# A two-layer graph kernel: the maxima over gathered rows are taken half a step later, and three groups of VectorE operations are dropped

## The chip, the cores and the metric

The kernel runs on one core of a Trainium2 chip. The core has five engines that work side by side and meet at semaphores: TensorE (PE in the profile; its weight loads are PEld), VectorE (DVE), ScalarE (ACT), GpSimd (POOL) and SyncE (SP), whose work here is to issue transfers. Sixteen DMA engines move data between HBM and SBUF. The metric is the device time of one execution in microseconds (us); lower is better.

## What is computed

The input is a batch of 8 graphs with 2,048 nodes of 256 features and a 0/1 adjacency matrix. Two layers follow each other, each on a layer-normed, rectified copy of its input, and each added to its input.

```python
# layer 0: the first 25 neighbours of a node, elementwise maximum of their rows
h = maximum(layernorm(x), 0)
idx = first 25 neighbours by node number           # top_k of -arange where adj != 0
agg = h[idx].max(axis=neighbour)                   # 0 joins in where the degree is <= 25
x = x + relu(concat(h, agg) @ W0 + b0)

# layer 1: graph attention with 4 heads of 64 columns
h = maximum(layernorm(x), 0)
hp = h @ W1[head]
w = leaky_relu(e_src[i] + e_dst[j], 0.01) where adj[i, j] == 1, else -1e9
out = relu(softmax(w) @ hp + bias) + hp
out = (out - mean(out)) / sqrt(var(out) + 1e-6) * gamma + beta    # per node and head
x = x + concat over heads(out)
```

## The kernel before

**Tiles and units.** Layer 0 goes by tiles of 128 nodes: 16 tiles (NT) a graph, 128 tiles in all. Layer 1 goes by units: one unit is one graph, one quarter of its nodes (512 rows) and one head, so that there are 128 units too. A step of the kernel does a part of several tiles and a part of up to three units. It has 16 slots (s = 0 to 15). Each engine has one program, written out by hand: for every step j and slot s a list of conditions says what this engine issues there. The order on an engine is that order and nothing else; engines meet only at semaphores.

**Layer 0, one tile.** With i = j + 1, ACT turns half a row of the adjacency into a mask at s = 3 and 7 of step i = k of tile k, PE transposes the mask, and packs it into keys (`group_bytes`, s = 13). In the next step (i = k + 1) VectorE finds the first 25 neighbours out of the keys in 21 pieces (`first_neighbours`, two pieces a slot from s = 0 to s = 10); the last one writes `idx` (L577). GpSimd waits for `idx` and issues 25 indirect gathers (L524), one for each neighbour, of 128 rows of 1 KB each, in two groups (`GROUPS`): 12 into `gath0`, then 13 into `gath1`. Each group has one buffer. Before GpSimd starts a group of tile k it waits until VectorE has taken both halves of the maximum (`red_ok`) of the same group of tile k-1. In step i = k + 2, `take_max` (L591) reduces a group in two halves of 128 columns: group 0 at s = 5 and 6, group 1 at s = 13 and 14 (`MAXES`), and `whole_max` joins the two at s = 15 into `agg` (L596). In step i = k + 3 PE turns `agg` (s = 1) and multiplies (`dense0`, s = 5), VectorE adds and norms (`residual_norm`, s = 7 to 12), ACT normalises, and PE projects to the four heads (s = 13 to 15). `idx` has two buffers, `hx` (which holds the tile's input) four.

**Layer 1, one unit.** For each of the 16 source tiles of a unit, ACT makes a 0/1 pattern `rb` (L1100), VectorE joins it with the mask to `gt` (L709, one a slot), and PE multiplies `gt` with the values (L953, into `acc`); `macc` (L969) is the same with the whole mask. In the next step `unit_rows` on VectorE combines them: `graw` = `acc` times `eA` (L728), `f0` = `mraw` minus `acc` (L732), times `eA1` (L735), plus `graw` (L737), then divided by its last column, plus bias, rectified, plus the input (L749). ACT sums each row (`row_sums`, L1105, s = 10), VectorE makes minus the mean of that (L758, piece 9, s = 12), ACT squares and takes the root (`row_squares`, s = 13), and in the step after that VectorE scales, adds and finishes (pieces 10 to 14). The exponentials `eA` and `eA1` are made by ACT once a graph out of `tmpn` and `tmpp`.

**Which step does what.** With all of layer 0 in steps -1 to 130, the graph's factors are made at j = 18, 34, ... (`FACTORS`), its 16 value tiles at j = 19 and 20, 35 and 36, ... (`VALUES`), and units begin at j = 20 (`EDGES`); the last unit's rows end at j = 149. So there are some 20 steps of layer 0 alone, 110 of both, and 20 of layer 1 alone. In the first 14 steps the normed table rows of all eight graphs are made too, two quarters of a graph a step (`norm_quarter`): SP loads `x`, VectorE takes statistics (L627, L635, L640), ACT normalises, SP stores.

**The check.** A fast path is only valid where every node has a neighbour, the adjacency holds 0 and 1 alone, and the exponents stay in range. `degmin` (L583, once a tile) keeps the least largest candidate for this; `whole_checks` folds it into `good` after the last tile, and does a check of the sums in `chk` once a graph.

Of the kernel before, what the change touches and what calls it, by code (L numbers as in the profile page):

```python
# [19 lines left out]
ALU = mybir.AluOpType  # L20
# [7 lines left out]
P = 128  # L28
# [18 lines left out]
RANGE = 60.0  # L47
Q = 4
# [5 lines left out]
FACTORS, VALUES, EDGES = NT + 2, NT + 3, NT + 4  # L54
# [40 lines left out]
def graph_layers(nc, x, adj, w0, b0, w1, a_src, a_dst, bias1, gamma1, beta1, c_ident, c_bits, c_base, c_bit, c_ofs, out):  # L95
    with ExitStack() as ctx:
# [66 lines left out]
        degmin = sb("degmin", [P, 1])  # L163
# [33 lines left out]
        tmpp = sb("tmpp", [P, NT, H])  # L197
        negd = sb("negd", [P, NT, H])
        eBB = sb("eBB", [P, NT, H, 2])
        eA = [sb(f"eA_{i}", [P, NT, H]) for i in range(2)]  # L200
        eA1 = [sb(f"eA1_{i}", [P, NT, H]) for i in range(2)]
# [17 lines left out]
        msum = sb("msum", [P, Q])  # L219
# [47 lines left out]
        msum_ok, negm_ok, sq2_ok, nm2_ok, app_ok = (sem("msum_ok"), sem("negm_ok"), sem("sq2_ok"),  # L267
# [79 lines left out]
        def whole_run(block):  # L347

            @block.sync
            def _(sp):  # L350
# [115 lines left out]
                for j in STEPS:  # L466
                    i = j + 1
                    for s in range(NT):
# [14 lines left out]
                        if s == 0 and tile_at(i - 4) is not None:  # L483
                            store_projected(i - 4)
# [15 lines left out]
                        if s == 7 and tile_at(i - 3) is not None:  # L500
                            store_x1(i - 3)
# [28 lines left out]
            def _(dve):  # L530
# [5 lines left out]
                def first_neighbours(k, piece):  # L536
# [107 lines left out]
                def factors(b, piece):  # L644
# [16 lines left out]
                    elif piece == 2:  # L661
# [4 lines left out]
                        free(dve, exp_ok, 4 * b)  # L666
# [14 lines left out]
                def values(n, piece):  # L681
# [4 lines left out]
                    if piece == 0:  # L686
# [3 lines left out]
                        dve.wait_ge(exp_ok, 4 * (n // NT + 1))  # L690
# [28 lines left out]
                def unit_rows(u, piece):  # L719
# [5 lines left out]
                    if piece == 0:  # L725

                        dve.wait_ge(gt_used, (u + 1) * NT)
                        rows.done(v.tensor_tensor(halves(graw[:]), gs[:, :, :, 0:E + 1], halves(each(eA[b % 2][:, t4, h], E + 1)),  # L728
# [4 lines left out]
                    elif piece == 2:  # L733
                        dve.wait_ge(acc_used, u + 1)
                        rows.done(v.tensor_tensor(f0[:], f0[:], each(eA1[b % 2][:, t4, h], E + 1), ALU.mult))  # L735
                    elif piece == 3:
                        rows.done(v.tensor_tensor(f0[:], f0[:], graw[:], ALU.add))  # L737
                    elif piece == 4:
# [641 lines left out]
```

## Time and profile before

| | |
|---|---|
| median of 3 runs | 5020.77 us (5017.56 to 5023.78) |
| the profiled execution's own time | 5026.68 us |
| its span | 5022.5 us |
| busy, DVE | 4116.7 us (82%) |
| busy, PE / POOL / ACT | 3457.1 (69%) / 3131.2 (62%) / 2925.7 us (58%) |
| moved by DMA | 901.29 MB, 179 GB/s in the mean |

The profile is of one execution, 0.12% above the median. Its busy times leave out instructions that only issue, branch or wait. GpSimd's busy share counts the gathers alone, without some 0.3 us between one and the next, which the profile calls "issue". The chain that ended last covers only the last microsecond, the closing check behind a barrier, and tells nothing of the 5 ms before. So the reading goes by waits and by stretches of the span.

### The profile page before, as it was taken

Reading aid. Unit: us, or ns where it says so; the run is one execution under the profiler, and the core shown is the slowest. Engines: PE = TensorE matmul, PEld = TensorE weight load, DVE = VectorE, ACT = ScalarE, POOL = GpSimd, SP = SyncE. Lnnn points to the kernel's source line nnn. Section 1 sums busy time; section 2 is a strip of 40 time slices with the busy share of each in tenths; the row PEclk is TensorE's granted clock in tenths of the full one; section 3 lists DMA queues with packets and bytes.
Section 4 is the critical chain, followed back from the end, with each engine's and each line's share of the span. In section 5 each row is a group of like instructions: output and inputs, shape, how many; then the busy total and the mean of one; then the engine's idle time right before and its main releaser. Section 6 shows DMA issues by size and latency. Waiting matters only on the chain. (4 is left out here: it accounts for less than half of the span.)

```text
span 5022.5 us, 142022 instructions
## 1 busy us (share of the span) xinstructions
PE 3457.1 (69%) x56348; PEld 3093.5 (62%) x56348; DVE 4116.7 (82%) x9952; ACT 2925.7 (58%) x7058; POOL 3131.2 (62%) x3204
## 2 busy tenths in 40 slices
PE   1223336777687777778587776777577776887898
PEld 0112126766576766677477766677577765776798
DVE  4666678888988889888988889888988888888666
ACT  3323225666666666666666666666666666665776
POOL 3556676776577766777677766767667766776000
PEclk9555558999799988999799987999799987988899
DMA  6677667777677776787677776777667776776221
GB/s 186 191 195 197 188 194 183 192 205 194 162 187 194 198 194 176 202 201 192 159 198 196 202 194 176 198 189 197 171 183 195 201 195 181 190 200 148 69 74 32
DMA packets 427900, 901.29 MB, mean 179 GB/s; under 512 B 77401, under 2 KB 242914, under 8 KB 427234
## 3 DMA queue, kind: packets, MB, share of 16 engines
q0 software_dynamic: 153600, 419.64, 39.3%
q1 hardware_dynamic: 273634, 472.57, 28.6%
q8 instruction: 444, 7.27, 0.6%
q14 instruction: 222, 1.82, 0.1%
HBM read 757.15 MB, written 134.75 MB: 178 GB/s over the span
## 5 line engine op out<-in xcount | busy, mean ns | idle before, releaser
L524 POOL DMA_INDIRECT gath<-table,idx x3200 | 3131.0, 978 | 1492.9 <-issue 944.4
L1100 ACT ACTIVATE rb<-srcb,kd 128x512 bf16<-128x512 f32 x2048 | 1430.5, 717 | 1237.5 <-DVE gt L709 1213.8
L953 PE MATMUL acc<-val,gt 128*128 128x130 bf16 x24576 | 1784.0, 234 | 143.7 <-DVE gt L709 128.9
L591 DVE TENSOR_REDUCE part<-gath 128x128 f32<-128x1536 f32 (+1 forms) x512 | 1478.3, 2888 | 386.1 <-DMA gath<-table,idx 371.1
L953 PEld LDWEIGHTS acc<-val,gt 128*128 128x128 bf16 x24576 | 1629.0, 105 | 243.0 <-DVE gt L709 160.4
L709 DVE TENSOR_TENSOR gt<-rb,maskq 128x512 bf16<-128x512 bf16 x2048 | 850.4, 418 | 101.8 <-ACT rb L1100 51.4
L969 PE MATMUL macc<-val,maskq 128*128 128x65 bf16 x24576 | 863.2, 196 | 35.6 <-issue 32.3
L969 PEld LDWEIGHTS macc<-val,maskq 128*128 128x128 bf16 x24576 | 827.1, 99 | 39.3 <-issue 39.1
L887 PE MATMUL tps<-identb,mask_h 128*128 128x128 bf16 x2048 | 181.5, 240 | 419.0 <-ACT mask_h L1021 418.6
L887 PEld LDWEIGHTS tps<-identb,mask_h 128*128 128x128 bf16 x2048 | 140.1, 108 | 449.0 <-ACT mask_h L1021 435.4
L876 PE MATMUL cps<-ident,hx 128*128 128x128 f32 x256 | 68.8, 361 | 338.2 <-ACT eT L1054 221.0
L1031 ACT ACTIVATE mT<-tps,minus 128x1024 bf16<-128x1024 bf16 x256 | 281.3, 1099 | 31.0 <-PE tps L887 30.9
L925 PE MATMUL cps<-r,h1T 128*128 128x264 f32 x512 | 187.4, 498 | 161.0 <-ACT h1T L1045 160.1
L917 PE MATMUL cps<-ident,h 128*128 128x128 f32 x256 | 64.7, 339 | 328.1 <-ACT h L1041 327.1
L1021 ACT ACTIVATE mask_h<-adj_h,minus 128x1024 bf16<-128x1024 int32 x256 | 290.4, 1135 | 0.0
L897 PE MATMUL kps<-w_sb,hT 128*128 128x256 f32 x1024 | 286.4, 428 | 0.8 <-ACT hT L1013 0.7
L1086 ACT CAST val<-flat 128x520 bf16<-128x520 f32 x256 | 157.3, 619 | 206.4 <-DVE flat L695 162.9
L876 PEld LDWEIGHTS cps<-ident,hx 128*128 128x128 f32 x256 | 31.6, 173 | 361.8 <-DVE agg L596 342.1
L917 PEld LDWEIGHTS cps<-ident,h 128*128 128x128 f32 x256 | 28.7, 157 | 338.1 <-ACT h L1041 337.8
L925 PEld LDWEIGHTS cps<-r,h1T 128*128 128x128 f32 x512 | 107.9, 234 | 203.1 <-ACT h1T L1045 189.0
L897 PEld LDWEIGHTS kps<-w_sb,hT 128*128 128x128 f32 x1024 | 207.5, 213 | 31.9 <-ACT hT L1013 1.6
L553 DVE MAX8 k<-key 128x8 f32<-128x256 f32 x512 | 214.9, 420 | 1.2
(134 smaller groups left out, 3911.1 us busy)
## 6 DMA issues: line engine op xcount, KB each, us to landing
adj_h<-adj SPq DMA_DIRECT2D x256, 512.0 KB
maskT_d<-mT SPq DMA_DIRECT2D x128, 512.0 KB
maskq<-maskT_d SPq DMA_DIRECT2D x128, 512.0 KB
gath<-table,idx POOLq DMA_INDIRECT x3200
srcb<-src_d SPq DMA_DIRECT2D x128, 256.0 KB
hp_d<-hps SPq DMA_DIRECT2D x128, 130.0 KB
hpl<-hp_d SPq DMA_DIRECT2D x128, 130.0 KB, 4.5
hq<-hp_d SPq DMA_DIRECT2D x32, 520.0 KB
```

The lines of the kernel that those rows point to most:

```text
L524: pool.indirect_dma_start(out=gath[g][:, i, :], out_offset=None, in_=table[0:(b + 1) * ROWS], in_offset=bass.IndirectOffsetOnAxis(ap=idx[k ...
L553: top.done(v.max(eight, key[:]))
L591: v.tensor_reduce(part[:, g, c], gath[g][:, :, c].rearrange("p s c -> p c s"), AX_X, ALU.max)\
L709: v.tensor_tensor(gt[n % D][:].rearrange("p (t r) -> p t r", t=Q), rb[n % DR][:].rearrange("p (t r) -> p t r", t=Q), maskq[q % 2][:, :, jt ...
L887: ins = turn(tps[:, i * P:(i + 1) * P], mask_h[hf][:, i * P:(i + 1) * P], identb[:])
L897: mm(o, hT[:, i, :], w0_sb[:, i, :], start=(i == 0), stop=False)
L925: mm(cps[:, 0:W1N], h1T[:, i, :], r1[:, i, :], start=(i == 0), stop=(i == 1))
L953: ins = mm(o, gt[n % D][:, t * P:(t + 1) * P], val[:, jt * H + h, part, :], start=(jt == 0 and part == 0 and t % 2 == 0), stop=(jt == NT - ...
L969: ins = mm(macc[:, t * w:(t + 1) * w], maskq[q % 2][:, t, jt, :], val[:, jt * H + h, part, E + 1:V], start=(t == 0 and jt == 0 and part == ...
L1021: a.activation(mask_h[hf][:], adj_h[hf][:], ACT.Square, bias=minus1[:, 0:1], scale=4.0, accum_out=chk[k // NT % 2][:, 0, m % (2 * NT):m % ...
L1031: a.activation(mT[k % 2][:, hf * (NT // 2):(hf + 1) * (NT // 2), :].rearrange("p t r -> p (t r)"), tps[:], ACT.Sign, bias=minus1[:, 0:1], ...
L1100: a.activation(rb[n % DR][:], srcb[h % 2][:], ACT.Relu, bias=kd[b % 2][:, jt, h:h + 1], scale=BIG).then_inc(relu_ok, 1)
```

## The change

It has five parts.

1. `MAXES`: group 0 of a tile is reduced at s = 13 and 14 of step i = k + 2 (it was s = 5 and 6), group 1 at s = 5 and 6 of step i = k + 3 (it was s = 13 and 14 of step k + 2), and `whole_max` follows at s = 7 of that step.
2. With it, all that comes after the maximum in layer 0 moves by one step (`DENSE` = 4 where 3 stood), and so do factors, values and units: units begin at j = 21, and there is one step more.
3. `eA` and `eA1` become one factor, `ratio` = exp(0.99 x), with x held between -70 and 70. Numerator and denominator of the softmax are both divided by `eA1`; so one multiplication of a unit (L735) goes, and in the factors one operation on VectorE and one exponential on ACT. The pieces of `unit_rows` behind it move up by one.
4. `row_sums` scales by -1/64 itself and accumulates into `negm`, so that L758 goes (in the last 16 units VectorE still does it).
5. `degmin` goes. `whole_checks` works the same condition out of `chk` once a graph with four small operations. A wait for VectorE's own earlier `idx` write is put ahead of the four `max` on `cand`.

```diff
-FACTORS, VALUES, EDGES = NT + 2, NT + 3, NT + 4
+DENSE = 4
+FACTORS, VALUES, EDGES = NT + DENSE - 1, NT + DENSE, NT + DENSE + 1
...
-                        if s == 7 and tile_at(i - 3) is not None:
-                            store_x1(i - 3)
+                        if s == 7 and tile_at(i - DENSE) is not None:
+                            store_x1(i - DENSE)
...
                         else:
+                            free(dve, idx_ok, k)
                             top.done(v.max(eight, cand[:]))
...
-                        if k == 0:
-                            top.done(v.tensor_copy(degmin[:], c32[:, 0:1]))
-                        else:
-                            top.done(v.tensor_tensor(degmin[:], degmin[:], c32[:, 0:1], ALU.min))
...
-                        link(v.tensor_scalar(tmpp[:], tmpn[:], 0.0, None, ALU.max))
-                        v.tensor_scalar(tmpn[:], tmpn[:], 0.0, None, ALU.min).then_inc(exp_in, 1)
+                        v.tensor_scalar(tmpn[:], tmpn[:], -FAR, FAR, ALU.max, ALU.min).then_inc(exp_in, 1)
...
-                        rows.done(v.tensor_tensor(f0[:], f0[:], each(eA1[b % 2][:, t4, h], E + 1), ALU.mult))
-                    elif piece == 3:
                         rows.done(v.tensor_tensor(f0[:], f0[:], graw[:], ALU.add))
...
                         if tail:
                             dve.wait_ge(hq_used, u + 1)
-                            link(v.tensor_reduce(msum[:], f1[:], AX_X, ALU.add))
-                        else:
-
-                            dve.wait_ge(msum_ok, (u + 1) * Q)
-                        v.tensor_scalar(negm[:], msum[:], -1.0 / E, None, ALU.mult).then_inc(negm_ok, 1)
+                            link(v.tensor_reduce(negm[:], f1[:], AX_X, ALU.add))
+                            v.tensor_scalar(negm[:], negm[:], -1.0 / E, None, ALU.mult).then_inc(negm_ok, Q)
...
-                ROWS_AT = {4: (0, 1), 5: (2, 3), 6: (4, 5), 7: (6, 7), 8: (8, None), 12: (9, None)}
+                ROWS_AT = {4: (0, 1), 5: (2, 3), 6: (4, 5), 7: (6, 7), 12: (8, None)}
...
-                MAXES = {5: (0, 0), 6: (0, 1), 13: (1, 0), 14: (1, 1)}
+                MAXES = {13: (0, 0, 0), 14: (0, 0, 1), 5: (1, 1, 0), 6: (1, 1, 1)}
...
+                    both = chk[b % 2][:, 0, :].rearrange("p (k f) -> p k f", f=2)
+                    link(v.tensor_tensor(deg[:], both[:, :, 0], both[:, :, 1], ALU.add))
+                    link(v.tensor_reduce(gtmp[:, 0:1], deg[:], AX_X, ALU.min))
+                    link(v.tensor_scalar(gtmp[:, 0:1], gtmp[:, 0:1], float(N), None, ALU.is_gt))
+                    link(v.tensor_tensor(good[:, 1:2], good[:, 1:2], gtmp[:, 0:1], ALU.min))
...
-                        if tile_at(i - 2) is not None and s in MAXES:
-                            take_max(i - 2, *MAXES[s])
-                        if tile_at(i - 2) is not None and s == 15:
-                            whole_max(i - 2)
+                        late, g, half = MAXES.get(s, (None, None, None))
+                        if late is not None and tile_at(i - 2 - late) is not None:
+                            take_max(i - 2 - late, g, half)
+                        if s == 7 and tile_at(i - 3) is not None:
+                            whole_max(i - 3)
...
-                        if s == 1 and tile_at(i - 3) is not None:
-                            turn_activations(i - 3)
+                        if s == 1 and tile_at(i - DENSE) is not None:
+                            turn_activations(i - DENSE)
...
-                        a.activation(eA[b % 2][:], tmpn[:], ACT.Exp, scale=1.0 - SLOPE).then_inc(exp_ok, 1)
-                        a.activation(eA1[b % 2][:], tmpp[:], ACT.Exp, scale=SLOPE - 1.0).then_inc(exp_ok, 1)
+                        a.activation(ratio[b % 2][:], tmpn[:], ACT.Exp, scale=1.0 - SLOPE).then_inc(exp_ok, 1)
...
-                        a.activation(f0[:, t, 0:E], f1[:, t, :], ACT.Identity, accum_out=msum[:, t:t + 1]).then_inc(msum_ok, 1)
+                        a.activation(f0[:, t, 0:E], f1[:, t, :], ACT.Identity, scale=-1.0 / E,
+                                     accum_out=negm[:, t:t + 1]).then_inc(negm_ok, 1)
...
-                    act.wait_ge(negm_ok, u + 1)
+                    act.wait_ge(negm_ok, (u + 1) * Q)
```

The order of VectorE's instructions in the stretch of both layers, from the write of `idx` at s = 10 to the maxima at s = 13 and 14, before. A row is line, operation, output and inputs, and the semaphores waited for; `g_in0` to `g_in11` are the landings of group 0, `g_in12` to `g_in24` those of group 1.

```order
L577 TENSOR_SCALAR idx<-c 128x25 [waits dve_c]
L583 TENSOR_TENSOR degmin<-degmin,c 128x1
L709 TENSOR_TENSOR gt<-rb,maskq 128x512 [waits gt_used,relu_ok]
L614 RECIPROCAL rs<-rs 128x1 [waits root1_ok]
L709 TENSOR_TENSOR gt<-rb,maskq 128x512 [waits gt_used,relu_ok]
L758 TENSOR_SCALAR negm<-msum 128x4 [waits msum_ok,dve_c]
L617 SCALAR_TENSOR_TENSOR rs<-mv,rs 128x1 [waits dve_c]
L709 TENSOR_TENSOR gt<-rb,maskq 128x512 [waits gt_used,relu_ok]
L591 TENSOR_REDUCE part<-gath 128x128 [waits g_in19,g_in18,g_in20,g_in17,g_in21,g_in16,g_in22,g_in15,g_in23,g_in14,g_in24,g_in13,g_in12]
L709 TENSOR_TENSOR gt<-rb,maskq 128x512 [waits gt_used,relu_ok]
L591 TENSOR_REDUCE part<-gath 128x128
```

The same place after (lines of the changed kernel; L703 is the join that was L709, L586 the maximum that was L591).

```order
L577 TENSOR_SCALAR idx<-c 128x25 [waits dve_c]
L703 TENSOR_TENSOR gt<-rb,maskq 128x512 [waits gt_used,relu_ok]
L609 RECIPROCAL rs<-rs 128x1 [waits root1_ok]
L703 TENSOR_TENSOR gt<-rb,maskq 128x512 [waits gt_used,relu_ok]
L612 SCALAR_TENSOR_TENSOR rs<-mv,rs 128x1 [waits dve_c]
L703 TENSOR_TENSOR gt<-rb,maskq 128x512 [waits gt_used,relu_ok]
L586 TENSOR_REDUCE part<-gath 128x128 [waits g_in6,g_in7,g_in5,g_in8,g_in4,g_in9,g_in3,g_in10,g_in2,g_in11,g_in1,g_in0]
L703 TENSOR_TENSOR gt<-rb,maskq 128x512 [waits gt_used,relu_ok]
L586 TENSOR_REDUCE part<-gath 128x128
```

`degmin` and `negm` are gone, and the maximum at s = 13 waits for group 0 of the tile before, where it waited for group 1 of it.

The same engine at s = 4 to 6, before.

```order
L558 TENSOR_SCALAR b<-ki 128x25 [waits dve_c]
L559 TENSOR_TENSOR an<-ki,bitc 128x200
L735 TENSOR_TENSOR f<-f,eA_0 128x260 [waits acc_used,dve_c]
L775 TENSOR_TENSOR f<-f,beta_b 128x256 [waits dve_c]
L562 TENSOR_TENSOR cand<-b,ofsc 128x200 [waits dve_c]
L737 TENSOR_TENSOR f<-f,graw 128x260 [waits dve_c]
L591 TENSOR_REDUCE part<-gath 128x128 [waits g_in6,g_in7,g_in5,g_in8,g_in4,g_in9,g_in3,g_in10,g_in2,g_in11,g_in1,g_in0]
```

And after.

```order
L557 TENSOR_SCALAR b<-ki 128x25 [waits dve_c]
L558 TENSOR_TENSOR an<-ki,bitc 128x200
L729 TENSOR_TENSOR f<-f,graw 128x260 [waits acc_used,dve_c]
L766 TENSOR_TENSOR f<-f,beta_b 128x256 [waits dve_c]
L561 TENSOR_TENSOR cand<-b,ofsc 128x200 [waits dve_c]
L732 TENSOR_SCALAR rden<-f 128x4 [waits dve_c]
L586 TENSOR_REDUCE part<-gath 128x128 [waits g_in19,g_in18,g_in20,g_in17,g_in21,g_in16,g_in22,g_in15,g_in23,g_in14,g_in24,g_in13,g_in12]
```

The multiplication by `eA1` is gone, the row work stands one piece further on, and the maximum at s = 5 waits for group 1 of the tile two before (in step i it is tile i-3), where it waited for group 0 of tile i-2.

## Rows read from the trace of the kernel before

**Rows 1.** The page: busy us of each engine, its share, its instructions.

```profile
PE 3457.1 (69%) x56348; PEld 3093.5 (62%) x56348; DVE 4116.7 (82%) x9952; ACT 2925.7 (58%) x7058; POOL 3131.2 (62%) x3204
```

**Rows 2.** Waits, whole span: engine, line, releaser: us in total, times, longest.

```profile
POOL gath L524 <- DVE idx L577: 542.4, 112, 65.5
DVE part L591 <- DMA gath<-table,idx: 371.1, 110, 12.1
...
DVE st L627 <- DMA x<-x: 170.3, 30, 9.5
```

**Rows 3.** Timeline of POOL: start us, us, engine, line, operation [idle before].

```profile
2010.66 0.95 POOL L524 DMA_INDIRECT gath<-table,idx  x1 [0.30 <-issue]
2012.91 0.95 POOL L524 DMA_INDIRECT gath<-table,idx  x1 [1.30 <-DVE idx L577]
...
2043.17 0.95 POOL L524 DMA_INDIRECT gath<-table,idx  x1 [0.30 <-issue]
```

**Rows 4.** Timeline of DVE in the same stretch.

```profile
2012.46 0.17 DVE L577 TENSOR_SCALAR idx<-c 128x25 uint32<-128x25 f32 x1
2012.55 0.15 DVE L583 TENSOR_TENSOR degmin<-degmin,c 128x1 f32<-128x1 f32 x1
2012.61 0.42 DVE L709 TENSOR_TENSOR gt<-rb,maskq 128x512 bf16<-128x512 bf16 x1
...
2014.57 0.17 DVE L758 TENSOR_SCALAR negm<-msum 128x4 f32<-128x4 f32 x1 [0.52 <-ACT f L1105]
2014.65 0.15 DVE L617 SCALAR_TENSOR_TENSOR rs<-mv,rs 128x1 f32<-128x1 f32 x1
...
2017.26 2.99 DVE L591 TENSOR_REDUCE part<-gath 128x128 f32<-128x1664 f32 x1 [2.12 <-DMA gath<-table,idx]
...
2031.51 0.42 DVE L735 TENSOR_TENSOR f<-f,eA 128x260 f32<-128x260 f32 x1
2031.97 0.43 DVE L775 TENSOR_TENSOR f<-f,beta_b 128x256 f32<-128x256 f32 x1
...
2033.00 2.82 DVE L591 TENSOR_REDUCE part<-gath 128x128 f32<-128x1536 f32 x1
...
2037.30 2.81 DVE L591 TENSOR_REDUCE part<-gath 128x128 f32<-128x1536 f32 x1
...
2044.97 0.17 DVE L577 TENSOR_SCALAR idx<-c 128x25 uint32<-128x25 f32 x1
...
2050.33 2.98 DVE L591 TENSOR_REDUCE part<-gath 128x128 f32<-128x1664 f32 x1 [2.69 <-DMA gath<-table,idx]
```

**Rows 5.** Windows, seven even stretches of 82 steps: us, busy us (instructions).

```profile
sum 2750.90, PE 2155.37 PEld 1944.83 DVE 2393.42 ACT 1732.42 POOL 1973.91; mean PE 307.91 PEld 277.83 DVE 341.92 ACT 247.49 POOL 281.99
```

**Rows 6.** Waits in one of these stretches, 12 steps, 1980.2 to 2380.0 us.

```profile
POOL gath L524 <- issue: 88.2, 287, 1.1
DVE part L591 <- DMA gath<-table,idx: 33.9, 14, 7.1
POOL gath L524 <- DVE idx L577: 26.0, 11, 4.1
```

**Rows 7.** Windows, six times each: factor step; two value steps; step behind.

```profile
sum 236.50, PE 151.17 PEld 134.78 DVE 193.74 ACT 141.47 POOL 144.74; mean PE 25.20 PEld 22.46 DVE 32.29 ACT 23.58 POOL 24.12
sum 559.60, PE 319.79 PEld 277.11 DVE 526.33 ACT 363.86 POOL 334.99; mean PE 53.30 PEld 46.19 DVE 87.72 ACT 60.64 POOL 55.83
sum 209.40, PE 206.38 PEld 196.50 DVE 177.04 ACT 129.62 POOL 143.75; mean PE 34.40 PEld 32.75 DVE 29.51 ACT 21.60 POOL 23.96
```

**Rows 8.** Waits of DVE in 12 steps of layer 0 alone, 97.3 to 559.0.

```profile
DVE st L627 <- DMA x<-x: 136.8, 24, 9.5
...
DVE part L591 <- DMA gath<-table,idx: 21.4, 5, 9.1
...
DVE part L591 <- issue: 5.8, 19, 0.8
```

**Rows 9.** Windows, 13 units at the end, behind the last gather.

```profile
4765.00:4986.10 221.10, 221.10 (x4996) 220.79 (x4994) 150.21 (x442) 159.96 (x339) 0.00 (x0) 1.00 0.19 58
```

More of the change, by code:

```diff
@@ L162, in graph_layers @@
         gtmp = sb("gtmp", [P, H])
-        degmin = sb("degmin", [P, 1])
+        deg = sb("deg", [P, NT])
         chk = [sb(f"chk{i}", [P, 2, 2 * NT]) for i in range(2)]
@@ L196, in graph_layers @@
         tmpn = sb("tmpn", [P, NT, H])
-        tmpp = sb("tmpp", [P, NT, H])
         negd = sb("negd", [P, NT, H])
         eBB = sb("eBB", [P, NT, H, 2])
-        eA = [sb(f"eA_{i}", [P, NT, H]) for i in range(2)]
-        eA1 = [sb(f"eA1_{i}", [P, NT, H]) for i in range(2)]
+        ratio = [sb(f"ratio{i}", [P, NT, H]) for i in range(2)]
         flat = sb("flat", [P, 3 * H * V])
@@ L482, in _ @@
                             sp.dma_start(table_g[:, N, :], zero_b).then_inc(zero_out, 16)
-                        if s == 0 and tile_at(i - 4) is not None:
-                            store_projected(i - 4)
+                        if s == 0 and tile_at(i - DENSE - 1) is not None:
+                            store_projected(i - DENSE - 1)
                         if value_at(j, s, -3) is not None:
@@ L727, in unit_rows @@
                         dve.wait_ge(gt_used, (u + 1) * NT)
-                        rows.done(v.tensor_tensor(halves(graw[:]), gs[:, :, :, 0:E + 1], halves(each(eA[b % 2][:, t4, h], E + 1)),
+                        rows.done(v.tensor_tensor(halves(graw[:]), gs[:, :, :, 0:E + 1], halves(each(ratio[b % 2][:, t4, h], E + 1)),
                                                   ALU.mult))
@@ L994, in _ @@
                             group_bytes(i)
-                        if s == 13 and tile_at(i - 3) is not None:
-                            turn_h1(i - 3)
-                        if s == 15 and tile_at(i - 3) is not None:
-                            project1(i - 3)
+                        if s == 13 and tile_at(i - DENSE) is not None:
+                            turn_h1(i - DENSE)
+                        if s == 15 and tile_at(i - DENSE) is not None:
+                            project1(i - DENSE)
                         u, t = masked_at(j, s)
@@ L1135, in _ @@
                         u0, u1, u2 = (unit_at(j - EDGES - d) for d in range(3))
-                        if s == 0 and tile_at(i - 4) is not None:
-                            projected_out(i - 4)
+                        if s == 0 and tile_at(i - DENSE - 1) is not None:
+                            projected_out(i - DENSE - 1)
                         if s in (3, 7) and tile_at(i) is not None:
                             make_mask(i, s // 7)
-                        if s == 3 and tile_at(i - 3) is not None:
-                            activations_out(i - 3)
+                        if s == 3 and tile_at(i - DENSE) is not None:
+                            activations_out(i - DENSE)
                         if s in (6, 10) and tile_at(i) is not None:
@@ L1146, in _ @@
                             factors(b, s - 9)
-                        if s == 10 and tile_at(i - 3) is not None:
-                            root1(i - 3)
+                        if s == 10 and tile_at(i - DENSE) is not None:
+                            root1(i - DENSE)
                         if s == 10 and u1 is not None and u1 < UNITS - NQ * H:
@@ L1152, in _ @@
                             row_squares(u1)
-                        if s == 12 and tile_at(i - 3) is not None:
-                            normalise(i - 3)
-                        if s == 14 and tile_at(i - 3) is not None:
-                            h1_out(i - 3)
+                        if s == 12 and tile_at(i - DENSE) is not None:
+                            normalise(i - DENSE)
+                        if s == 14 and tile_at(i - DENSE) is not None:
+                            h1_out(i - DENSE)
                         u = masked_out_at(j, s)
```

42 lines of the change are left out of this document (19 added, 23 removed).

## The prediction

> **What bounds the kernel now.** I read the busy shares first [rows 1]: no engine is full over the span, VectorE comes nearest with 82%. So the limit is either different from stretch to stretch or a ring of waits. The chain that ended last says nothing here, so the list of waits came next [rows 2]. GpSimd waits 542.4 us for VectorE's `idx`, and VectorE waits 371.1 us for GpSimd's gathers. Two engines that wait for each other, neither of them full, make a ring; the timeline shows it.
>
> One tile's gathers: `idx` is written at 2012.46 [rows 4], the first gather starts at 2012.91, the last one of 25 at 2043.17 and ends at 2044.12 [rows 3]. VectorE can start that tile's group 1 maximum only at 2050.33, after 2.69 us of waiting [rows 4]; so the last gather landed 6.2 us after its issue ended. From the same maximum of the tile before (2017.26) VectorE needs until 2044.97 to reach the next `idx` [rows 4]: 27.7 us. The ring is `idx` of tile k, gathers of k, maximum of group 1 of k, `idx` of k+2: 0.45 + 31.2 + 6.2 + 27.7 = 65.6 us for two steps, 32.8 us a step.
>
> Against it stand what each engine needs alone. I cut seven stretches, each of even steps with both layers, 82 steps together [rows 5]: 2750.9 / 82 = 33.55 us a step. GpSimd: 1973.9 us of gathers plus 82 x 25 gaps of 0.307 us (88.2 / 287 in [rows 6]), 2603 us, or 31.75 a step. VectorE is busy for 2393.4 / 82 = 29.2 us; its idle time is 4.36 us a step, of which gathers make 33.9 / 12 = 2.83 in the stretch of [rows 6], so some 1.5 are other waits and its own pace is 30.7. PE is busy 26.3 us. So the ring costs 1.8 us over GpSimd's own pace, and that is bounded by nothing but where the maxima stand.
>
> **The change part by part.**
>
> *The maxima.* After the change group 0 of a tile is taken at s = 13 of the step after its `idx`, group 1 at s = 5 of the step behind that. Both stand half a step later, so the ring through `idx` gets 16 us more and is out of the way. What replaces it are the rings of the two buffers, which were slack: GpSimd may only start a group when VectorE has taken the same group of the tile before. Since `idx` of the new tile (s = 10) now comes ahead of the maximum of group 0 (s = 13, 14), GpSimd's first gather waits for that maximum and no longer for `idx`. Group 0: 0.45 us from VectorE to GpSimd, 12 gathers (12 x 1.27 - 0.3 = 14.9), landing, two halves with a join between (2.82 + 0.33 + 2.81 = 6.0): 21.4 us plus landing. Group 1: 0.45 + 16.2 + landing + 7.6, since between its halves stand six other operations (2033.00 to 2040.11 for group 0 at that place now [rows 4], 7.1, plus 0.35 for the longer reductions and 0.15 for what is moved in front): 24.3 us plus landing. Below 31.75 us both leave GpSimd as the limit; group 1 allows 7.5 us of landing. The rows show 6.2 and, for the tile before (last gather end 2011.61, maximum 2017.26), 5.65. The longest wait in 14 is 7.1 us where the mean is 2.4 [rows 6], so single landings reach 10 us. I take one tile in six 1 us too late: 0.17 us a step. The ends are 0 (landings as shown) and 1 us (all near 8.5). So the 82 steps come down from 33.55 to 31.92: **134 us off**, bounds 80 and 148.
>
> *The dropped operations* count only where VectorE is the limit. L735 took 0.46 us (2031.51 to the next start at 2031.97), `degmin` 0.06 to 0.15, L758 0.08 plus 0.52 of waiting for ACT [rows 4]: 1.1 us a step. In the even steps it is cover, VectorE's pace goes to 29.6 where GpSimd's is 31.75, and it is worth nothing there. The step of a graph's factors [rows 7] took 39.4 us with 32.3 of VectorE; without the wait for gathers it needs 32.3 + 1.5 - 1.1 = 32.7, still above GpSimd: **40 us off** in six. The two value steps take 93.3 us, VectorE busy for 87.7, GpSimd far below: VectorE is the limit and 2 x 1.1 us go each time, **13 us off** in six. The step behind is PE's: 34.4 of 34.9 us busy [rows 7]; **nothing** goes there.
>
> *The added work.* The four operations of `whole_checks`, at 0.15 us like L617 [rows 4], come once a graph in an even step, under VectorE's new 2 us of idle time. The wait put ahead of the four `max` is for a write of the step before; between 0 and 0.1 us a step, under the same cover. One exponential less for ACT, once a graph, and a scale in `row_sums`, which has the same form, are nothing. If the cover is gone (VectorE the limit everywhere), all this costs at most 82 x 0.1 + 8 x 0.6 = 13 us.
>
> *Layer 0 alone.* In 12 steps of 461.7 us VectorE waits 136.8 us for `x` and 27.2 for gathers [rows 8]. The second part goes; some of it comes back as a longer wait for `x`, whose load is sent when ACT has normed the quarter before, that is partly behind these same maxima. Bounds 0 and 29 (13 steps); I take the middle, **17 us off**. For the steps around the first graph's factors I book nothing.
>
> *One step more.* Everything behind the maximum moves by a step on PE, ACT, VectorE and SP's queue alike (`store_x1`, `store_projected`, the loads of `x1`, `hq`, `src`), so the order among them stays; PE loses its wait for `agg`. `hx` has four buffers and is freed one step later, and its load at s = 12 needs what was done at s = 12 of the step before: no wait. But when the last gather is done there is one unit more to go, at PE's pace: 221.1 us for 13 units, PE full [rows 9]: **17 us on**, up to 22 where the last maxima stand beside it.
>
> Sum: -134 - 40 - 13 - 17 + 17 = -187 us. On the profiled execution's own 5026.7 us (span 5022.5, 4.2 around it) that is 4840 us. This execution lay 5.9 us above the median of the runs, so I predict 4834 us against 5020.8, 3.7% less.
>
> **A rule against it.** Landings of 5.65 and 6.2 us carry the argument [rows 3, 4]. The Trainium skill, DMA: Bandwidth & Descriptors, section "Anatomy of one DMA — SWDGE (gpsimd) path", puts a transfer from GpSimd's queue at about 2.0 us plus its bytes over 436 GB/s, which for 128 KB is an estimate of 2.3 us. By that rule the ring would be 61.7 us for two steps, 30.8 a step, GpSimd's 31.75 would already be the limit and the 134 us would not be there. The trace doesn't agree: 6.2 us from issue to use, with SP's loads and stores running beside.
>
> **The rivals.**
>
> *A smaller gain: another engine stops the even steps short of GpSimd's pace.* PE works in order and waits for ACT several times a step; in the step behind the values it reached 34.4 us of work in 34.9 [rows 7], so it can be filled. With 26.3 us of work [rows 5] it becomes the limit above 31.9 if over 5.6 us of its waits are real round trips. If even steps stop at 32.7, 82 x 0.85 = 70 us remain of the 134: 4898 us. For it: PE's order. Against it: PE idles 7.2 us a step now [rows 5], and the turn that waits for `agg` right at the start of a step gets half a step of slack.
>
> *The ring was not the limit.* If VectorE's waits for gathers only pass on a delay that GpSimd has anyway, the even steps stay at 33.55; what is left is 6 x 1.1 + 13 off and 17 on: 5018 us. The rule of the page above leads here too. Against it: GpSimd idles 26.0 us for `idx` in the same 12 steps [rows 6], so it isn't full.
>
> *Slower: the buffer of group 1 becomes the clock.* The place is GpSimd's wait for the maximum at s = 6. Its ring is 24.3 us plus landing. At 9.25 us of landing in all tiles it gives 33.55, no gain in even steps; with gains of 53 in the factor and value steps left, it loses from about 9.9 us on. Landings would have to move there because gathers now end among SP's loads at s = 4 to 12. At 11 us: 35.3 a step, 82 x 1.75 = 144 on, 40 + 13 less: 5110 us. For it: waits of 7.1 us show that some landings are near it. Against it: both shown are near 6, and with GpSimd as clock group 1 ends its issue some 11 us after the maximum at s = 13 starts, ahead of s = 4, where SP sends less.
>
> *The change doesn't do what it says* (the order is as it was): excluded by the two places in the section on the change.
>
> **How the numbers follow.** Forecast 0.78, smaller gain 0.12, ring not the limit 0.03, slower by the buffer 0.05; the rest, 0.02, is a gain above my bounds. The forecast's own bounds: 80 to 148 in the even steps, 30 to 42 and 10 to 16 in the others, 0 to 29 at the start, 10 to 22 for the step more: 4796 to 4923 us if all fell to one end, which is not likely above, while GpSimd's own pace (31.75 with some slow gathers in it) may fall a little, which the bounds leave out. The range takes in the smaller-gain case and leaves 1 in 10 on each side: **4780 to 4905 us**. A difference of 0.2% (10 us) is about what a measurement of this kernel can tell from none. Faster by more: 0.92; same: 0.03; slower: 0.05.
>
> **What the profile after would show.** Right: in even steps some 31.9 us between two writes of `idx`, GpSimd without a wait for `idx` and hardly one for `part`, VectorE idle 2 us a step before the maxima, factor steps near 33 us, value steps 92 a pair, the step behind still 35, units at the end at 17.0. Wrong: GpSimd waiting for `part` in most tiles (the buffer), PE full in even steps, landings of group 1 over 7.5 us, or the first 13 steps as long as before.

## The result, and the profile after

The changed kernel takes 5169.05 us (median of 4 runs, 5166.92 to 5173.76) where the kernel before, on the same chip, takes 5022.27: a ratio of 1.029, 95% interval 1.0274 to 1.0307. I had forecast 4834 us, 3.7% less. It is 2.9% slower. The profiled execution has a span of 5163.1 us, 140.6 more than before.

The busy times of the page, as in [rows 1]:

```profile
PE 3485.3 (68%) x56348; PEld 3114.4 (60%) x56348; DVE 4057.1 (79%) x9606; ACT 2904.5 (56%) x7050; POOL 3245.9 (63%) x3204
```

VectorE does 60 us less, which is the dropped work. GpSimd is busy for 115 us more with the same 3,200 gathers. The waits over the whole span, as in [rows 2]:

```profile
POOL gath L523 <- DVE part L586: 516.4, 192, 13.0
DVE part L586 <- DMA gath<-table,idx: 460.9, 99, 11.0
DVE st L622 <- DMA x<-x: 231.9, 30, 14.2
POOL gath L523 <- DVE idx L577: 69.4, 5, 68.2
```

GpSimd's wait for `idx` is gone (68.2 of the 69.4 us are one wait, for the first tile), as forecast. In its place stands a wait for `part`, the maxima, 516.4 us. VectorE's wait for gathers did not fall, it rose by 90 us. One ring was opened and another closed.

The timeline shows the new ring. GpSimd first (columns as in [rows 3]); 2162.32 is the first gather of group 1 of a tile, 2178.75 its last, then come the 12 of group 0 of the next tile up to 2194.20:

```profile
2162.32 0.94 POOL L523 DMA_INDIRECT gath<-table,idx  x1 [2.36 <-DVE part L586]
2163.57 1.92 POOL L523 DMA_INDIRECT gath<-table,idx  x1 [0.30 <-issue]
...
2178.75 0.95 POOL L523 DMA_INDIRECT gath<-table,idx  x1 [0.31 <-issue]
...
2194.20 0.95 POOL L523 DMA_INDIRECT gath<-table,idx  x1 [0.30 <-issue]
2199.57 0.94 POOL L523 DMA_INDIRECT gath<-table,idx  x1 [4.42 <-DVE part L586]
```

And VectorE's maxima of group 1 in the same stretch (the second half of one tile, both halves of the next):

```profile
2159.06 2.99 DVE L586 TENSOR_REDUCE part<-gath 128x128 f32<-128x1664 f32 x1
...
2191.68 2.94 DVE L586 TENSOR_REDUCE part<-gath 128x128 f32<-128x1664 f32 x1 [7.79 <-DMA gath<-table,idx]
...
2196.29 3.01 DVE L586 TENSOR_REDUCE part<-gath 128x128 f32<-128x1664 f32 x1
```

The maximum ends at 2162.05, and 0.27 us later the gathers start. Their last issue ends at 2179.70. VectorE stands for 7.79 us until 2191.68, so the last one landed some 12 us after its issue. The two halves end at 2199.30, and 0.27 us later the next gathers start: 37.25 us a round. Over all even steps I took the same parts out of the trace, tile by tile: the maximum starts within 0.3 us of the landing in all tiles but one (79% before the change), and GpSimd's next gather of group 1 starts within 0.6 us of the maximum's end in 65% of them (2% before). In the mean the ring is 0.27 + 17.2 (issue) + 8.56 (landing) + 0.12 + 7.65 (maximum) = 33.8 us. In the tiles that are left GpSimd comes later; with its mean start of 0.65 us behind the maximum, in place of 0.27, the sum is 34.2 us.

By stretches, in the windows of [rows 5] and [rows 7] (even steps, 81 of them here; factor step, two value steps and step behind, six of each):

```profile
sum 2767.30, PE 2156.78 PEld 1944.16 DVE 2324.95 ACT 1695.81 POOL 2043.29; mean PE 308.11 PEld 277.74 DVE 332.14 ACT 242.26 POOL 291.90
sum 217.60, PE 137.66 PEld 122.38 DVE 189.34 ACT 137.42 POOL 162.20; mean PE 22.94 PEld 20.40 DVE 31.56 ACT 22.90 POOL 27.03
sum 571.70, PE 315.69 PEld 275.33 DVE 519.69 ACT 364.35 POOL 340.57; mean PE 52.61 PEld 45.89 DVE 86.62 ACT 60.73 POOL 56.76
sum 247.60, PE 216.25 PEld 204.34 DVE 174.97 ACT 129.50 POOL 147.12; mean PE 36.04 PEld 34.06 DVE 29.16 ACT 21.58 POOL 24.52
```

An even step takes 34.16 us (33.55 before), about 50 us in all. The six factor steps give 19 us back, the value steps cost 12, the steps behind 38. The first unit starts at 830.2 us where it was 770.3, that is 60 more, and from the start of unit 107, about where the gathers end, to the last instruction it is 4 less. Together some 137 of the 140.6 us.

In the 12 steps of layer 0 alone (91.9 to 589.6 us, 36 us longer than in [rows 8]) two waits stand out:

```profile
DVE st L622 <- DMA x<-x: 195.8, 24, 14.2
...
POOL gath L523 <- DVE part L586: 126.6, 21, 12.4
```

VectorE's waits for gathers are gone there, and the waits for `x` are 59 us longer than in [rows 8].

### The profile page after: what moved, and what is told of

Read it like the earlier page. It is cut to its first block and busy times, and to the rows that moved or that the text cites. A ratio compares the mean times of both kernels' runs of the same rounds, so it can differ in the third digit from the quotient of the medians.

```text
span 5163.1 us, 142317 instructions
## 1 busy us (share of the span) xinstructions
PE 3485.3 (68%) x56348; PEld 3114.4 (60%) x56348; DVE 4057.1 (79%) x9606; ACT 2904.5 (56%) x7050; POOL 3245.9 (63%) x3204
## 3 DMA queue, kind: packets, MB, share of 16 engines
q1 hardware_dynamic: 273634, 472.57, 27.9%
## 5 line engine op out<-in xcount | busy, mean ns | idle before, releaser
L523 POOL DMA_INDIRECT gath<-table,idx x3200 | 3245.7, 1014 | 1504.9 <-issue 919.1
L1090 ACT ACTIVATE rb<-srcb,kd 128x512 bf16<-128x512 f32 x2048 | 1412.8, 715 | 1250.9 <-DVE gt L703 1236.0
L944 PE MATMUL acc<-val,gt 128*128 128x130 bf16 x24576 | 1730.1, 230 | 388.9 <-DVE gt L703 385.6
L944 PEld LDWEIGHTS acc<-val,gt 128*128 128x128 bf16 x24576 | 1571.2, 103 | 482.5 <-DVE gt L703 434.0
L586 DVE TENSOR_REDUCE part<-gath 128x128 f32<-128x1536 f32 (+1 forms) x512 | 1475.5, 2883 | 484.9 <-DMA gath<-table,idx 460.9
L960 PE MATMUL macc<-val,maskq 128*128 128x65 bf16 x24576 | 928.5, 201 | 77.1 <-issue 73.4
L703 DVE TENSOR_TENSOR gt<-rb,maskq 128x512 bf16<-128x512 bf16 x2048 | 846.5, 421 | 151.2 <-PE acc L944 91.9
L960 PEld LDWEIGHTS macc<-val,maskq 128*128 128x128 bf16 x24576 | 894.3, 103 | 81.6 <-issue 81.5
L878 PE MATMUL tps<-identb,mask_h 128*128 128x128 bf16 x2048 | 209.2, 264 | 525.6 <-ACT mask_h L1012 525.6
L878 PEld LDWEIGHTS tps<-identb,mask_h 128*128 128x128 bf16 x2048 | 157.1, 118 | 573.7 <-ACT mask_h L1012 559.5
L622 DVE BATCH_NORM_STATS2 st<-x 128x6 f32<-128x256 f32 x128 | 45.0, 414 | 232.0 <-DMA x<-x 231.9
L574 DVE MAX8 c<-cand 128x8 f32<-128x200 f32 x512 | 185.0, 361 | 1.1
```

Of the source, the lines that this page charges most:

```text
L523: pool.indirect_dma_start(out=gath[g][:, i, :], out_offset=None, in_=table[0:(b + 1) * ROWS], in_offset=bass.IndirectOffsetOnAxis(ap=idx[k ...
L586: v.tensor_reduce(part[:, g, c], gath[g][:, :, c].rearrange("p s c -> p c s"), AX_X, ALU.max)\
L703: v.tensor_tensor(gt[n % D][:].rearrange("p (t r) -> p t r", t=Q), rb[n % DR][:].rearrange("p (t r) -> p t r", t=Q), maskq[q % 2][:, :, jt ...
L878: ins = turn(tps[:, i * P:(i + 1) * P], mask_h[hf][:, i * P:(i + 1) * P], identb[:])
L944: ins = mm(o, gt[n % D][:, t * P:(t + 1) * P], val[:, jt * H + h, part, :], start=(jt == 0 and part == 0 and t % 2 == 0), stop=(jt == NT - ...
L960: ins = mm(macc[:, t * w:(t + 1) * w], maskq[q % 2][:, t, jt, :], val[:, jt * H + h, part, E + 1:V], start=(t == 0 and jt == 0 and part == ...
```

## A look at the landings

Why does group 1 land so late and group 0 not? I measured, for each gather, when its last part landed, and took the distance from one landing to the next (means over tiles 20 to 127, worked out from the trace's landing events):

```
us between landings             gathers 2 to 7   gathers 19 to 24   landing of group 1, median (p90)
before                               0.71             1.83              6.4 ( 8.7)
after                                0.64             1.94              8.1 (11.0)
```

GpSimd issues one every 1.27 us. The late gathers land more slowly than they are issued, before and after, so a queue builds up behind them. What is different about them is the data. A node has 16 neighbours in the mean (2,048 times 0.0078125 in the reference's input) and there are 25 slots. A slot without a neighbour gets the index N, the row of zeros. By that distribution some nine in ten of the reads in gathers 19 to 24 are of one and the same row of 1 KB, and next to none in gathers 2 to 7.

## The experiments

Theory A: reads of that one row are slow, they set the landing of group 1, and the change put that landing on a ring. Rival B: the landings are late because SP's loads run at that time. Rival C: the ring of group 1 is not the limit; VectorE's own work and waits are. Ratios are to the kernel before, run on the same chip as the kernel in question (5042.7 us for three of the runs, 5052.0 for four, 5045.95 for the two that ran once).

**The empty slots spread.** An empty slot takes the node's first neighbour again. Rows are rectified, so the maximum is the same.

```diff
-v.tensor_scalar(idx[k % 2][:], c32[:, 0:S], -1.0, float(k // NT * ROWS + N), ALU.mult, ALU.add)\
+top.done(v.scalar_tensor_tensor(pad[:], c32[:, 0:S], 0.0, c32[:, 0:1].to_broadcast([P, S]),
+                                ALU.is_equal, ALU.mult))
+top.ready()
+top.done(v.tensor_tensor(pad[:], pad[:], c32[:, 0:S], ALU.add))
+top.ready()
+v.tensor_scalar(idx[k % 2][:], pad[:], -1.0, float(k // NT * ROWS + N), ALU.mult, ALU.add)\
```

> The changed kernel, but an empty neighbour slot takes the node's first neighbour again and not the row of zeros (the maximum is the same, as rows are rectified); two small VectorE operations a tile more, some 0.3 us. A node has 16 neighbours in the mean and there are 25 slots, so that nearly all 128 rows of a late gather are one and the same row of 1 KB. Theory 'one row': this makes the late gathers slow (in both traces gathers 19 to 24 land 1.6 to 2.1 us apart, gathers 2 to 7 some 0.6 us), and the landing of group 1 (median 8.05 us) falls to some 2 us; the ring of group 1 comes to 17 + 2 + 7.6 us, and the even steps fall from 34.2 to between 30 and 32 us: 4900 to 4990 us. Theory 'SP's loads': the late gathers are slow because the loads of the adjacency and the masks go through the same engines; landing stays near 8 us and the time rises with the two operations, 5160 to 5210 us.

Measured: 4828.87 us, ratio 0.9583 (0.9564 to 0.9601), faster than both kernels and than I expected (4900 to 4990). Gathers 19 to 24 land 1.47 us apart, the landing of group 1 falls to 3.8 us (expected: 2). The waits over the whole span, and the even windows:

```profile
DVE part L592 <- DMA gath<-table,idx: 251.7, 114, 8.2
POOL gath L524 <- DVE part L592: 203.8, 71, 12.1
```

```profile
sum 2583.30, PE 2082.77 PEld 1872.90 DVE 2355.96 ACT 1694.16 POOL 1970.08; mean PE 297.54 PEld 267.56 DVE 336.57 ACT 242.02 POOL 281.44
```

31.89 us a step. In 12 of these steps (1898.3 to 2281.6 us) GpSimd waits for nothing but itself:

```profile
POOL gath L524 <- issue: 90.2, 296, 0.3
...
POOL gath L524 <- DVE part L592: 0.9, 3, 0.3
```

So the row is the larger part of the late landing: SP's queue moves the same 472.57 MB as before. And GpSimd's own pace is the limit that I had forecast for the changed kernel (31.92 us a step and 3.7% off in all; here 31.89 and 4.2%).

B is not out with it, since the landing is 3.8 us and not 2. In 12 tiles of layer 0 alone of this run I set each gather's landing, counted from the end of GpSimd's instruction, against what SP's queue moved from its issue until 2 us after that end. With under 5 GB/s the median landing is 1.8 us, with over 200 GB/s it is 5.2 us; the kernel before with spread slots (below) gives the same two figures. The rows read are distinct in both. So SP's transfers are a second part of the landing, as far as they can be read from a trace; no run here changes them.

**The ring made shorter, the row kept.** 15 gathers in group 0, 10 in group 1.

```diff
-GROUPS = (range(0, 12), range(12, S))
+GROUPS = (range(0, 15), range(15, S))
```

> The changed kernel with 15 gathers in group 0 and 10 in group 1 (12 and 13 before). Theory 'the ring of group 1': issue falls from 17.3 to 13 us and the maximum from 7.6 to 5.9 us, the landing may rise by 2 us; ring some 29 to 31 us, so the even steps fall from 34.2 to about 32 us, where GpSimd's 25 gathers in a row (31.8 us) are the limit: 4970 to 5060 us. Rival 'not the ring, VectorE's own work and its waits spread over the step': the sum of both maxima is as before, 5155 to 5185 us.

Measured: 4998.87 us, ratio 0.9911 (0.9890 to 0.9932), within the expectation for the ring, against 1.029. C falls, since the sum of both maxima is as before. The even windows and the steps behind:

```profile
sum 2643.30, PE 2122.41 PEld 1913.40 DVE 2324.30 ACT 1697.37 POOL 1996.61; mean PE 303.20 PEld 273.34 DVE 332.04 ACT 242.48 POOL 285.23
sum 263.20, PE 220.37 PEld 207.52 DVE 174.65 ACT 130.16 POOL 144.86; mean PE 36.73 PEld 34.59 DVE 29.11 ACT 21.69 POOL 24.14
```

32.63 us an even step. The steps behind the values stay long, 43.9 us; the ring of group 1 in the even steps is not what makes them so.

**The slow gathers in the other group.** Group 0 takes the late neighbours, group 1 the early ones.

```diff
-GROUPS = (range(0, 12), range(12, S))
+GROUPS = (range(13, S), range(0, 13))
```

> The changed kernel, zero row and all, but group 0 takes the late neighbours 13 to 24 (12 gathers) and group 1 the early ones 0 to 12 (13 gathers). As many slow gathers, in the other group. Theory 'the landing of group 1 stands on its ring': its gathers are now the fast ones, landing some 2 to 4 us instead of 8; group 0's slow ones have the time that VectorE leaves them; even steps fall from 34.2 to 32 or 33 us: 4860 to 5000 us. Rival 'the slow gathers cost the same wherever they stand, since they fill the queue': group 0's ring takes 12 gathers at some 1.9 us, 23 us, and 7 us of maximum beside the time that it waits for group 1's issue; even steps stay at 34 us or more, 5120 us or over.

Measured: 4884.74 us, ratio 0.9674 (0.9650 to 0.9699). The reads of the one row are all still there; only their place changed. The landing of group 1 is 4.0 us, that of group 0 rises from 1.9 to 6.3, which costs little, since group 0's ring has room: 0.3 + 15 + 6.3 + 5.8 = 27 us. The even windows:

```profile
sum 2622.20, PE 2096.19 PEld 1885.21 DVE 2329.52 ACT 1696.36 POOL 2006.34; mean PE 299.46 PEld 269.32 DVE 332.79 ACT 242.34 POOL 286.62
```

32.37 us a step. The other losses go as well: the first unit starts at 742 us (830 after), VectorE's wait for `x` in the 12 steps of layer 0 alone (95.2 to 508.7 us) falls to this,

```profile
DVE st L622 <- DMA x<-x: 111.3, 24, 7.8
```

and the steps behind take 36.8 us. So the long start and the long step behind hang on where the slow gathers stand, too.

**The row by itself.** Every gather at the row of zeros:

```diff
-v.tensor_scalar(idx[k % 2][:], c32[:, 0:S], -1.0, float(k // NT * ROWS + N), ALU.mult, ALU.add)\
+v.tensor_scalar(idx[k % 2][:], c32[:, 0:S], 0.0, float(k // NT * ROWS + N), ALU.mult, ALU.add)\
```

> The changed kernel with every gather of every tile at the row of zeros (the maximum of layer 0 is left out by that: it is zero everywhere; all the work is done). It measures the one row by itself: if 128 reads of one row take some 1.9 to 2.1 us a gather, as the late gathers of the traces suggest, all 25 land that far apart, a tile takes 48 to 52 us, and the kernel some 6300 to 7200 us. If the late gathers were slow for another reason (their place behind 19 others, SP's loads at that time), the early ones stay at 0.6 to 1.3 us and the time stays under 5400 us.

Measured in one run: 7093.79 us. All gathers but the first of group 1 land 1.7 to 2.4 us apart, gathers 2 to 7 at 1.90, where they stood at 0.64. The even windows give 49.0 us a step:

```profile
sum 3971.50, PE 2377.59 PEld 2159.72 DVE 2340.31 ACT 1707.67 POOL 2072.27; mean PE 339.66 PEld 308.53 DVE 334.33 ACT 243.95 POOL 296.04
```

**Four rows for one.** As in the first experiment, but an empty slot takes row N, N-1, N-2 or N-3: `away` holds 0, 1, 2 and 3 in the four quarters of the partitions.

```diff
-c32[:, 0:1].to_broadcast([P, S])
+away[:, 0:1].to_broadcast([P, S])
```

> The changed kernel with empty slots spread over four rows only: partitions 0 to 31 take the row of zeros, 32 to 63 the row ahead of it, and so on (three of the four hold a node's values, so the maximum of layer 0 isn't the reference's; all the work is done). The four lie side by side in 4 KB. Theory 'many reads of one row at once': 32 reads of a row in place of 128 take most of the delay away; late gathers land 1.2 to 1.5 us apart, 4830 to 4950 us. Rival 'few rows, one small stretch of HBM': the gaps stay at 1.7 to 2.1 us, 5050 us or more.

Measured in one run: 4830.26 us, where it was 4828.87 with every empty slot spread. The gaps of gathers 19 to 24 are 1.45 us. So it is the many reads of one row, not the small stretch of HBM. The page's line for the gathers' queue (packets, MB, share of 16 engines' span) of the changed kernel, of this one and of the one with the single row:

```profile
q0 software_dynamic: 153600, 419.64, 41.4%
```

```profile
q0 software_dynamic: 153600, 419.64, 29.6%
```

```profile
q0 software_dynamic: 153600, 419.64, 64.8%
```

The same packets and bytes: 0.67, 0.45 and 1.44 us of all 16 engines for one gather (share times span by 3,200).

**What the move is worth without the row.** The kernel before, with the empty slots spread as above; and the same with the three groups of operations out.

> The kernel before, with the empty slots spread as in the changed kernel that took 4829 us; operations and maxima as before. It tells whether the move of the maxima is worth anything once the landings are short. Theory 'the move pays then': here GpSimd still waits for idx of the next tile while VectorE waits for group 1, so the even steps stay between 32.5 and 33.5 us; 4880 to 4980 us. Rival 'the one row was all of it': with landings of 2 to 4 us GpSimd issues without a pause here too (25 times 1.29 us = 32.3 us a step) and the step more is saved, 4780 to 4840 us.

> The same with the three groups of operations out: only the move of the maxima and the step more part it from the changed kernel with spread slots (4829 us). Against the kernel before with spread slots: nothing in the even steps if GpSimd is their limit, some 5 to 25 us in the factor and value steps, where VectorE or PE end last. If the gathers were what hid the dropped operations, it is 30 us or more.

Measured: 4926.51 us (0.9764, 0.9743 to 0.9786) and 4917.98 us (0.9734, 0.9718 to 0.9751). With the maxima moved it was 4828.87 (0.9583). By the ratios (0.9583 over 0.9734 = 0.984) the move of the maxima with its step more is worth 1.6%, some 80 us, once the landings are short, so the rival that the row was all of it falls. The even windows of the first of the two give 33.0 us a step, the second gives the same, and with the maxima moved it was 31.89:

```profile
sum 2704.90, PE 2131.64 PEld 1912.20 DVE 2425.77 ACT 1730.72 POOL 1981.67; mean PE 304.52 PEld 273.17 DVE 346.54 ACT 247.25 POOL 283.10
```

The old ring is still seen in the kernel before with spread slots, in 11 even steps and the factor step behind them (1955.1 to 2355.7):

```profile
DVE part L597 <- DMA gath<-table,idx: 30.9, 15, 3.3
POOL gath L525 <- DVE idx L583: 17.9, 10, 3.3
```

**The operations out alone, and the step more alone.** First the changed kernel with the maxima back in their places and without the step more (`DENSE` = 3):

```diff
-DENSE = 4
+DENSE = 3
...
-MAXES = {13: (0, 0, 0), 14: (0, 0, 1), 5: (1, 1, 0), 6: (1, 1, 1)}
+MAXES = {5: (0, 0, 0), 6: (0, 0, 1), 13: (0, 1, 0), 14: (0, 1, 1)}
...
-                        if s == 7 and tile_at(i - 3) is not None:
-                            whole_max(i - 3)
+                        if s == 15 and tile_at(i - 2) is not None:
+                            whole_max(i - 2)
```

> The kernel before with the three groups of VectorE operations out and nothing moved (maxima in their old places, layer 0 in 130 steps). Every theory here agrees that the dropped operations are worth little and cost nothing: the even steps stay near 33.5 us, since they end with gathers that VectorE waits for, and only the steps that make factors and values shorten. 4995 to 5020 us. If it is over 5030, the dropped operations themselves carry a part of the loss of the changed kernel, and the moves less than the whole.

Then the maxima back, but the step more kept (`DENSE` = 4, `whole_max(i - 3)` at s = 4, behind the turn of the last `agg`):

> The operations out, the maxima in their old places, the dense stage one step later (DENSE = 4; the two parts are joined at s = 4 of the step behind). Against the run with the operations out alone (1.0036 of before) it prices the step more. The prediction's term was +17 us at the end (1.007 of before). Theory 'it falls at the start': the units begin one step later, about +29 us (1.009 to 1.010). In both cases even steps stay at some 33.5 us; if they lengthen, the later dense stage is itself a part of the loss.

Measured: ratios 1.0036 (1.0023 to 1.0049) and 1.0041 (1.0027 to 1.0054). The even windows of the two:

```profile
sum 2775.10, PE 2153.28 PEld 1935.54 DVE 2352.66 ACT 1731.86 POOL 1995.97; mean PE 307.61 PEld 276.51 DVE 336.09 ACT 247.41 POOL 285.14
```

```profile
sum 2745.80, PE 2136.16 PEld 1922.84 DVE 2322.76 ACT 1703.36 POOL 1976.35; mean PE 305.17 PEld 274.69 DVE 331.82 ACT 243.34 POOL 282.34
```

33.84 and 33.90 us a step. VectorE does 0.5 us less in a step than in [rows 5] and gets nothing for it, since it waits for gathers anyway. That the operations out alone come out 0.36% slower I had not expected, and no run here explains it; with short landings they bring 0.3%, with intervals that overlap. The step more costs 32 us until the first unit (776 to 808 us), 13 come back from the start of unit 107 to the end, 4 between: 15 by the spans, 2 to 3 by the ratios, whose intervals overlap; both prices expected, 17 and 29 us, lie above the ratio's interval. So by the ratios, of the 2.9% the operations make 0.4, the step more next to nothing, and the place of the maxima 2.5: some 125 us.

## Why the prediction was wrong

*The step that failed is the landing in the ring of group 1.* The part on the maxima made that ring "24.3 us plus landing" and put in 6.2 and 5.65 us, from two tiles [rows 3, 4], with a mean lateness of 0.17. Measured in all even tiles of before, the landing is 6.75 us in the mean, after the change 8.56; one in ten is over 8.7 and over 11 (table above). The 24.3 came to 25.3, since the 13 gathers take 17.2 us to issue and not 16.2: the second of group 1 takes 1.51 us in the mean (0.96 before). So the ring came out 3.6 us over the 30.2 that 24.3 and a landing of 5.9 make: 1.0 is the issue, 0.8 that the two tiles shown lie below the mean, and 1.8 that the landing rose with the move itself, where the prediction let it stand. 31.92 us a step were forecast; the ring is 33.8 and the step 34.16: 50 us on where 134 off were booked.

*Why the move lengthened the landing* no run isolates, but the traces show what goes with it. In the even steps after the change SP's queue moves 194 to 253 GB/s while gathers 14 to 17 are issued (109 to 166 before). When the row's gathers begin, at gather 18, a landing takes 4.3 us (3.2 before), and they land 1.94 us apart, so it grows. With the slots spread it stands at 4.5 us at gather 14 and is down to 2.3 at gather 19.

*Behind it stands an assumption that I did not test.* Landing was taken as something that the moment gives, SP's loads above all; the rival "buffer of group 1" argued by them too. It is at least as much the data: with the slots spread, and all else as after the change, the mean landing in the even steps is 4.28 us where it was 8.56. That rival named the right wait, place and break-even (9.25 us with my 24.3, 8.2 with the measured 25.3), and got 1 chance in 20, since both landings shown were near 6. Its reason was half right: SP's loads do count, but in the even steps they fall on gathers 14 to 17 above all; while gathers 21 to 23 are issued SP's queue moves under 15 GB/s. The landing of the late gathers one by one, which the trace of before already has, would have told: 1.83 us between landings, 1.27 between issues.

*The factor and value steps.* 40 us off were booked for the first, 19 came; 13 off for the second, 12 on came. In the value steps it is the slow gathers' place: with them in the other group the six pairs take 554.6 us, 5 off. In the factor steps the place is not enough: the six take 216.7 us with the slow gathers in the other group, as after the change (217.6), and 205.4 us, 31 off, with the slots spread. The three windows in this order:

```profile
sum 554.60, PE 312.99 PEld 272.62 DVE 519.82 ACT 361.57 POOL 348.97; mean PE 52.16 PEld 45.44 DVE 86.64 ACT 60.26 POOL 58.16
sum 216.70, PE 140.90 PEld 125.25 DVE 188.95 ACT 140.68 POOL 166.25; mean PE 23.48 PEld 20.88 DVE 31.49 ACT 23.45 POOL 27.71
sum 205.40, PE 136.02 PEld 120.91 DVE 191.02 ACT 139.24 POOL 158.03; mean PE 22.67 PEld 20.15 DVE 31.84 ACT 23.21 POOL 26.34
```

*The step behind the values.* Booked at nothing because PE fills it [rows 7]. It is 38 us longer, and PE is not full any more (36.0 of 41.3 us). With the slow gathers in the other group it is 36.8 us long, so the gathers' place is the cause; the way from there to PE I can't show, as with the split of 15 and 10 it stays at 43.9.

*Layer 0 alone.* Gathers went out of VectorE's waits, as I wrote, but what I let come back in part (the wait for `x`) came back with 59 us for 27: 17 off were booked, 31 on measured in 13 steps, and the remaining 29 of the 60 before the first unit are the step more. It has the same cause: with the slots spread the first unit starts at 744 us, with the slow gathers in the other group at 742.

*One step more.* 17 us booked, 15 by the spans, 2 to 3 by the ratios: the size stays open between them. The place was right as the prediction counted it: with the step more by itself the last gather ends no later (4648 us, 4654 without), and from there to the end it takes 423 us, 402 without. Counted by units, the same step is paid at the start and partly given back at the end.

*Two bounds do not follow from their own working.* With all landings 1 us too late the even steps come to 32.75 us, which leaves 66 us off and not 80; and the middle of 0 and 29 us is 14.5, not 17. Neither brings the measured time into the range.

*The rule on transfers from GpSimd's queue* was set against landings of 6 us. The Trainium skill, DMA: Bandwidth & Descriptors, section "Anatomy of one DMA — SWDGE (gpsimd) path", leads to an estimate of 2.3 us. Gathers of distinct rows agree with it, within some 0.5 us, where SP's queue is idle: with spread slots and the maxima moved the landing of group 1 in the first 13 tiles is 1.9 us (median), where it was 8.6 with the one row. In the kernel before with spread slots it is 6.1 us in the same tiles: its last gathers meet SP's loads there.

*What was right:* the ring through `idx` existed and is gone, GpSimd's pace of 31.75 us is the next limit behind both rings (31.89 with the slots spread), and the dropped operations are cover in the even steps (33.0 us with and without them once the slots are spread).

## What to carry to other kernels

When a wait is moved from one ring to another, take the mean and the tail of the latency in the new ring from all rounds of the trace, not from two; and ask first what the latency is made of: the part that comes from the data moves along, and the part that comes from other transfers changes with the place. Where padded indices of a gather all point at one row, spread them. The node's first neighbour in place of the one row cost two small operations a tile and brought 2.4% to the kernel before and 6.9% to the changed one (0.9583 over 1.029). For the time four rows were enough here; they would have to be rows that leave the maximum as it is, which was not run. A change that loses can be right but for one thing: the moved maxima cost 2.5% with the one row and bring 1.6% without it, the step more included.

## What the hardware showed that I had not expected

128 reads of 1 KB from one row take some 1.9 us a gather, all along a tile's 25 gathers. With the empty slots spread over four adjacent rows the late gathers land 1.45 us apart, 1.94 with the one row. The reads' own time on the queue is 1.44 us of all 16 engines with every read at one row, against 0.45 with four. Without the one row a gather lands 1.8 us after its issue beside an idle SP queue and 5.2 us beside one that moves over 200 GB/s. And GpSimd's gathers are not all alike: 0.95 us mostly, but in the changed kernel 1.51 in the mean for the second of group 1, and single ones of 1.9, with the one row everywhere as well (1.54); with the slots spread it is 1.13. What holds them up there no run here shows.
